# An own order for the last four steps of a windowed-attention stream, with the output inside it

## What was changed

The step loops end with step 29; the work of steps 30 to 33 is listed by hand for TensorE, ScalarE and VectorE. The scores, softmax, attention and projection of the last tile (29) go in two halves of 512 columns, and of each copy out of PSUM ScalarE takes the first half and VectorE the second. The last tile's keys are turned in R2, and their copies for a following tile are left out. In the last layer x is written to a buffer of its own, from which four tiles of the output are centred as soon as they are there, and the last tile alone; `finish` is gone.

```diff
-        stream(nc, z, a, t, loads)
-        finish(nc, z, t, out)
+        stream(nc, z, a, t, loads, out)
...
+            def turn_last_keys():
+                wait(pe, "k_rotated", LAST)
+                wait(pe, "values_in_sbuf", LAST)
+                transposes(KEYS_LAST, rotated_k, "k_transposed")
...
+                for p in range(4 * h, 4 * h + 4):
+                    for b in range(WPT):
+                        w = slice(b * WIN, (b + 1) * WIN)
+                        o = LAST % 2 * P + b * WIN
+                        mm = pe.matmul(SCORES[w, p * P:(p + 1) * P], queries_t[:, p, w], keys_t[:, p, :, o:o + K2], start=True, stop=True)
+                mm.then_inc(s["scores_made"], 1)
...
+            def ffn_out_last():
+                pe.wait_ge(loads["w2"], 16 * (layer(LAST) + 1))
+                for c in range(HC):
+                    wait(pe, "activations_made", LAST + c)
+                    mm = pe.matmul(FFN_LAST, w2[:, layer(LAST) % 2, c * DIM:(c + 1) * DIM], activated[:, c, :], start=(c == 0), stop=(c == HC - 1))
+                mm.then_inc(s["ffn_projected"], 1)
+
+            def finals():
+
+                pe.wait_ge(s["x_ready"], LAST + 1)
+                for g in range(4):
+                    mm = pe.matmul(FINAL[:, g * P:(g + 1) * P], x_last[0][:, g * P:(g + 1) * P], t["center"][:, :], start=True, stop=True)
+                mm.then_inc(s["final_made"], 1)
...
-                freed(("mid_added", i + 1), ("x_ready", i - 1), ("activations_made", i - 1))
+                if i + 1 < LAST:
+                    freed(("mid_added", i + 1))
+                else:
+                    freed(("x_ready", i - 1))
...
-            for n in range(FIRST_STEP, STEPS):
+            for n in range(FIRST_STEP, TILES):
...
+            turn_queries(LAST)
+            ffn_out(LAST - 3)
+            turn_attn(LAST - 1)
+            last_scores(0)
+            last_scores(1)
+            ffn_gate(LAST - 2)
+            project_attn(LAST - 1)
+            ffn_hidden(LAST - 2)
+            turn_last_probs(0)
+            centre(LAST - 1)
+            turn_last_probs(1)
+            attend_last(0)
+            variance(LAST - 1)
+            ffn_out(LAST - 2)
+            attend_last(1)
+            turn_last_attn(0)
+            ffn_gate(LAST - 1)
+            turn_last_attn(1)
+            project_last(0)
+            project_last(1)
+            ffn_hidden(LAST - 1)
+            centre(LAST)
+            variance(LAST)
+            ffn_out(LAST - 1)
+            ffn_gate(LAST)
+            ffn_hidden(LAST)
+            finals()
+            ffn_out_last()
+            last_final()
...
+            place_last_keys()
+            place_queries(LAST)
+            place_attn(LAST - 1)
+            gelu(LAST - 2)
+            last_exponentials(0)
+            last_exponentials(1)
+            place_last_probs()
+            square_mid(LAST - 1)
+            inverse_deviation(LAST - 1)
+            act.preload_act_table_set(GELU)
+            place_last_attn()
+            last_gates(LAST - 1)
+            act.preload_act_table_set(LN_EXP)
+            square_mid(LAST)
+            inverse_deviation(LAST)
+            act.preload_act_table_set(GELU)
+            last_gates(LAST)
...
+            subtract_last_maxima(0)
+            subtract_last_maxima(1)
+            add_attention(LAST - 1)
+            activate(LAST - 2)
+            sum_last_probs(0)
+            sum_last_probs(1)
+            dve.wait_ge(s["exp_sums"], LAST + 2)
+            dve.reciprocal(inv_prob_sum[:, :], prob_sum[:, :]).then_inc(s["sums_inverted"], 1)
+            place_last_probs()
+            norm_last_attn(0)
+            norm_mid(LAST - 1)
+            add_ffn(LAST - 2)
+            norm_last_attn(1)
+            place_last_attn()
+            add_attention(LAST)
...
+            sp.wait_ge(s["final_ready"], 4)
+            sp.dma_start(out[:, 0:4, :], Y[1].rearrange("p (g n) -> p g n", n=DIM)).then_inc(s["stored"], 16)
+            sp.wait_ge(s["last_ready"], 1)
+            sp.dma_start(out[:, 4, :], Y[0]).then_inc(s["stored"], 16)
+            sp.wait_ge(s["stored"], 32)
```

More of the change, by code:

```diff
@@ L879, in chunks, with stream @@
     release(nc, s)
-def stream(nc, z, a, t, loads):
+def stream(nc, z, a, t, loads, out):
     DIM, DH, HALF, HEADS, PAIRS, INNER, HC, LAYERS, TILES = z.DIM, z.DH, z.HALF, z.HEADS, z.PAIRS, z.INNER, z.HC, z.LAYERS, z.TILES
@@ L922, in stream @@
                                             "mid_sum", "mid_var", "mid_log", "mid_scale"))
+        final_var, final_log, final_scale = (sb("final_" + n, [P, 4]) for n in ("var", "log", "scale"))
+        last_var, last_log, last_scale = (sb("last_" + n, [P, 1]) for n in ("var", "log", "scale"))
         s = semaphores(nc, "s_", "biases_made biases_added out_made out_squared gated_made gated_summed gated_centred gated_squared out_var_made gated_var_made gated_v_made "
@@ L932, in stream @@
                        "mid_added mid_centred mid_squared variance_made variance_logged rstd_ready mid_normed "
-                       "gate_made gelu_made hidden_made activations_made ffn_projected")
+                       "gate_made gelu_made hidden_made activations_made ffn_projected "
+                       "final_made final_squared final_summed final_logged final_rstd final_ready last_made last_squared last_logged last_rstd last_ready stored")
         block = ctx.enter_context(nc.Block())
@@ L952, in stream @@
         BY_VECTOR = 2
+        LAST = TILES - 1
+        x_last = t["wqkv"][:, 0, :], t["wqkv"][:, 1, 0:P]
+        Y = t["wqkv"][:, 1, P:2 * P], t["wqkv"][:, 2, :]
+        FINAL, FINAL_LAST = R2[:, 0:4 * P], R0[:, 512:512 + P]
+        PROJECTED_LAST, FFN_LAST = R0[:, 0:P], R0[:, P:2 * P]
+        KEYS_LAST = R2
         NC1 = 2 * HC
@@ L965, in here, with half, x_of_last_layer @@
             return 0 <= n < TILES
+        def half(x, h):
+            return x[:, h * 512:(h + 1) * 512]
+        def x_of_last_layer(i, rows):
+            g = i % NT
+            return x_last[0][rows, g * P:(g + 1) * P] if g < 4 else x_last[1][rows, :]
         def halves_split(n):
@@ L1056, in turn_queries @@
                 wait(pe, "q_rotated", i)
-                freed(("k_in_sbuf", i), ("probs_in_sbuf", i - 1), ("maxima_subtracted", i - 1), ("q_in_sbuf", i - 1))
+                if i < LAST:
+                    freed(("k_in_sbuf", i))
+                else:
+                    wait(pe, "probs_in_sbuf", i - 1)
                 transposes(QUERIES_TURNED, rotated_q, "q_transposed")
@@ L1090, in attend, with last_scores @@
                 mm.then_inc(s["attn_made"], 1)
+            def turn_last_keys():
+                wait(pe, "k_rotated", LAST)
+                wait(pe, "values_in_sbuf", LAST)
+                transposes(KEYS_LAST, rotated_k, "k_transposed")
+            def last_scores(h):
+                if h == 0:
+                    wait(pe, "q_in_sbuf", LAST)
+                    wait(pe, "k_in_sbuf", LAST)
+                    wait(pe, "probs_in_sbuf", LAST - 1)
+                for p in range(4 * h, 4 * h + 4):
[4 more added lines that the diff above has]
+                mm.then_inc(s["scores_made"], 1)
@@ new lines, in turn_half, with turn_last_probs, attend_last @@
+            def turn_half(region, src, sig, h):
+                for p in range(4 * h, 4 * h + 4):
+                    mm = pe.transpose(region[:, p * P:(p + 1) * P], src[:, p * P:(p + 1) * P], ident[:, :])
+                mm.then_inc(s[sig], 1)
+            def turn_last_probs(h):
+                wait(pe, "exps_made", LAST + h)
+                turn_half(PROBS_TURNED, probs[:, :, :, :].rearrange("p c a k -> p (c a k)"), "probs_transposed", h)
+            def attend_last(h):
+                wait(pe, "probs_in_sbuf", LAST + h)
+                wait_by_window(pe, LAST)
+                wait(pe, "attn_in_sbuf", LAST - 1)
+                for p in range(4 * h, 4 * h + 4):
+                    for b in range(WPT):
+                        w = slice(b * WIN, (b + 1) * WIN)
+                        mm = pe.matmul(ATTENDED[w, p * P:(p + 1) * P], probs_t[:, p, w], window_values[:, LAST % 2, b, :, p * DH:(p + 1) * DH],
+                                       start=True, stop=True)
+                mm.then_inc(s["attn_made"], 1)
@@ new lines, in turn_last_attn, with project_last @@
+            def turn_last_attn(h):
+                wait(pe, "attn_normed", LAST + h)
+                turn_half(ATTN_TURNED, attn_out, "attn_transposed", h)
+            def project_last(h):
+                pe.wait_ge(loads["wo"], 16 * (layer(LAST) + 1))
+                wait(pe, "attn_in_sbuf", LAST + h)
+                for p in range(4 * h, 4 * h + 4):
+                    mm = pe.matmul(PROJECTED_LAST, wo[:, layer(LAST) % 2, p * DIM:(p + 1) * DIM], attn_out_t[:, p, :], start=(p == 0), stop=(p == PAIRS - 1))
+                if h == 1:
+                    mm.then_inc(s["attn_projected"], 1)
@@ L1092, in turn_attn, with last_final @@
```

(139 more changed lines are left out.)

## The program it belongs to

```python
# k, v, q: causal depthwise convolutions; a chunked memory of 16 steps; out = norm(...) * gate   (first part, not touched)
x = hidden + layernorm(memory(layernorm(hidden)))
y = layernorm(x)
for i in range(6):
    y = attn_layer(shift_tokens(y), Wqkv[i], q_scale[i], k_scale[i], Wo[i]) + y   # 16 heads of 64, windows of 32 and the one before
    y = ffn_layer(shift_tokens(y), ln_g[i], ln_b[i], W1[i], b1[i], W2[i], b2[i]) + y   # gelu gate, hidden width 341
return x + layernorm(y)
```

## Baseline

| | |
|---|---|
| median of 3 runs | 677.0 us (676.55 to 677.34) |
| the profiled execution | 677.77 us, span of its slowest core 675.9 us |
| spans of the 8 cores | 671.6 to 675.9 us |
| PE busy | 603.3 us (89%) |
| ACT busy | 550.5 us (81%) |
| DVE busy | 534.3 us (79%) |
| POOL busy | 516.2 us (76%) |

### Its profile

The page is one execution under the profiler, slowest core; times in us unless marked ns, Lnnn a source line. Parts: engine busy times, 40 slices in busy tenths (PEclk is TensorE's granted clock), DMA queues, the critical chain, the costliest instruction groups (busy, mean ns, idle before and its releaser), DMA issues. The chain is left out here.

```text
span 675.9 us, 18802 instructions; the slowest of 8 cores (671.6 to 675.9 us)
## 1 busy us (share of the span) xinstructions
PE 603.3 (89%) x7085; PEld 519.4 (77%) x7085; DVE 534.3 (79%) x1035; ACT 550.5 (81%) x942; POOL 516.2 (76%) x412
## 2 busy tenths in 40 slices
PE   3446898787899999999999999999999999999873
PEld 1334666585688888888888888888888888888763
DVE  5956768584788888888888888888898888888553
ACT  3877778414689999999999989999999999898756
POOL 2135666254599999999999999999999999999500
PEclk9755555656899999999999999999999999999996
DMA  2571240103323333343333533335333343222200
GB/s 54 103 147 32 75 149 26 43 1 79 79 66 100 88 81 80 79 124 94 80 81 82 142 84 79 85 84 141 78 78 89 82 107 72 67 70 69 64 13 21
DMA packets 45674, 53.43 MB, mean 79 GB/s; under 512 B 14576, under 2 KB 25104, under 8 KB 45456
## 3 DMA queue, kind: packets, MB, share of 16 engines
q1 hardware_dynamic: 45584, 52.23, 31.2%
HBM read 18.31 MB, written 0.33 MB: 28 GB/s over the span
## 5 line engine op out<-in xcount | busy, mean ns | idle before, releaser
L1592 POOL TENSOR_TENSOR rotated_k<-normed_k,scaled_tables 128x1024 f32<-128x1024 f32 x30 | 71.1, 2371 | 21.6 <-PE R L1014 12.5
L1596 POOL TENSOR_TENSOR normed_k<-normed_k,scaled_tables 128x1024 f32<-128x1024 f32 x30 | 73.5, 2450 | 0.1
L1226 ACT ACTIVATE keys_t<-R 64x1024 f32<-64x1024 f32 x60 | 61.1, 1019 | 14.5 <-PE R L1014 14.2
L1600 POOL TENSOR_TENSOR rotated_k<-rotated_k,normed_k 128x1024 f32<-128x1024 f32 x30 | 71.7, 2391 | 0.2
L1450 DVE TENSOR_TENSOR attn_out<-R,inv_prob_sum 128x1024 f32<-128x1024 f32 x30 | 36.7, 1225 | 41.1 <-PE R L1088 41.1
L1600 POOL TENSOR_TENSOR rotated_q<-rotated_q,normed_q 128x1024 f32<-128x1024 f32 x28 | 66.7, 2381 | 2.2
L1596 POOL TENSOR_TENSOR normed_q<-normed_q,scaled_tables 128x1024 f32<-128x1024 f32 x28 | 66.9, 2390 | 0.0
L1592 POOL TENSOR_TENSOR rotated_q<-normed_q,scaled_tables 128x1024 f32<-128x1024 f32 x28 | 66.2, 2364 | 0.5 <-DVE normed_q L1387 0.5
L1073 PE MATMUL R<-keys_t,queries_t 128*32 128x128 f32 x1920 | 60.3, 279 | 2.8 <-ACT queries_t L1218 2.2
L1102 PEld LDWEIGHTS b<-attn_out_t,wo 128*128 128x128 f32 x480 | 57.9, 191 | 3.5 <-issue 1.0
L1088 PE MATMUL R<-window_values,probs_t 128*32 128x128 f32 x1920 | 59.0, 275 | 0.9 <-ACT probs_t L1248 0.9
(11 more groups left out here) (299 smaller groups left out, 1785.4 us busy)
## 6 DMA issues: line engine op xcount, KB each, us to landing
window_values<-values_raw SPq DMA_DIRECT2D x480, 64.0 KB, 2.0
wqkv<-in_Wqkv SPq DMA_DIRECT2D x36, 256.0 KB, 3.1
wo<-in_Wo SPq DMA_DIRECT2D x6, 512.0 KB, 4.5
w<-in_W SPq DMA_DIRECT2D x1, 2304.0 KB, 11.3
window_values<-keys_t SPq DMA_DIRECT2D x4, 512.0 KB, 9.0
w<-in_W SPq DMA_DIRECT2D x6, 192.0 KB, 4.4
X<-in_hidden SPq DMA_DIRECT2D x2, 256.0 KB, 3.5
tab<-in_rotary SPq DMA_DIRECT2D x1, 320.0 KB, 5.2
```

The costliest lines, as they stand in the source:

```text
L1226: ins = act.activation(keys_t[rows, :, head, o:o + P], by_pair(KEYS_TURNED[rows, :]), ACT.Copy)
L1592: pool.tensor_tensor(Q4(rotated[:, :]), swapped(normed[:, :]), table(i % 2, c + 1), ALU.mult).then_inc(s[x + "_sin"], 1)
L1596: pool.tensor_tensor(Q4(normed[:, :]), Q4(normed[:, :]), table(i % 2, c), ALU.mult).then_inc(s[x + "_cos"], 1)
L1600: pool.tensor_tensor(rotated[:, :], rotated[:, :], normed[:, :], ALU.add).then_inc(s[x + "_rotated"], 1)
```

## A guess before measuring

The prediction took one chain of engines waiting for each other, not an engine, to bound the kernel's end. Savings of 6.4 (output) + 4.7 (scores and halves) + 1 (feed-forward) - 1 (store) = 11.1 us gave 666.0 us, range 663.0 to 669.5.

## Measured

Change in run time: -1.6%.

The changed kernel takes 667.08 us (665.66 to 667.46, 4 runs) against 677.17 us of before in the same rounds: ratio 0.9839, 95% interval 0.9816 to 0.9862, 10.1 us less. One execution of the experiment in which ScalarE copies both halves took 742.51 us, with a mean granted clock of 0.76 to 0.78 on cores 4 to 7 and about 0.90 on the others, and is left out of that experiment's figures.

The account below looks back on a forecast made before the run.

Parts of the forecast that it names:

- The output: End block after the last x: four of five tiles done during the last feed-forward; 2.1 us left of 8.5, saving 6.4.
- The last scores 1.7 us earlier: Before the last tile's scores: two key copies dropped (about 0.7 us), keys turned in another bank; scores start near 638.3.
- Halves: Last scores to last attention sum: masking, exponential and four copies overlap by halves, saving 3 us of 17.15.
- The last feed-forward part: 8.3 us after the last attention sum loses about 1: hidden product skips waiting for previous x, output product starts per chunk.
- The store: At the end: four tiles leave in one 256 KB transfer just ahead of the last, landing perhaps 1 us later.
- The way to a slower kernel: Granted clock falls to 0.6 over last 40 us, doubling matmuls; halves' fixed costs add; near 680 us; slower 0.02.

## Afterwards

### Why the prediction was right, and which of its terms were off

The forecast was 666.0 us in a range of 663.0 to 669.5; 667.08 us was measured. The main cause of the gain is that work which stood in a row at the very end was laid beside other work. Nearly half of it is the output: with the old output block put back behind the stream, and nothing else changed, the kernel took 671.93 us, 4.85 more. The rest is mostly the last tile's way: with its softmax and attention whole again the kernel took 668.97 us, 1.9 more, and with the last keys turned in the region of their queries the last scores started 2.2 us later. The time of the softmax and attention rests on TensorE's clock as well, and no term of the forecast held a gain from the clock.

- *The output, forecast 6.4 us off the path.* The mechanism was right, the size 1 us too large. The block's 8.5 us were read on the profiled core; on the seven others it took 7.36 us. On the profiled core TensorE's granted clock was 0.50 from the start of the block, and its 20 matmuls and their way to ScalarE took 2.56 us, where a core at full clock took 1.44. What is left behind the last x is 1.93 us (2.1 forecast), so 5.4 us are saved on most cores (7.36 - 1.93).
- *The last scores 1.7 us earlier, through another region and two dropped key copies.* 1.93 us were measured, but the step put 0.7 of it down to the copies, and that part failed. With the two copies put back, and the keys still turned in another region than the queries, the scores started at the same time (14.01 us after those of the tile before, against 14.00). With the keys back in the queries' region, and the copies left out, they came at 16.2 us. With the regions apart the queries' turn waits for GpSimd's rotation, not for the keys to be copied out, and two more copies fit ahead of it. What dropping the copies would be worth in the shared region was not tried: there they did stand on the way (in the kernel before, the queries are turned 0.14 us after the last of them).
- *Halves, forecast 3 us between the last scores and the attention sum.* At an equal clock 2.2 to 2.3 us (17.26 whole, 14.94 in halves; the new order alone gives nothing there). In five of eight cores of the kernel before there were 1.6 us more to gain: TensorE idled 2.39 us behind VectorE's softmax passes, its granted clock was then 0.55 over 3.6 us, and its products up to the turned probabilities took 1.6 to 1.8 times as long (0.83 us became 1.49). By the Trainium skill ("TensorE: Matmul & The Clock Gate", What's actually happening) the clock has two levels, 1.2 and 2.4 GHz, and goes by how busy the engine has lately been. The rows agree on two levels, 0.50 and 1.00, and the falls came right behind idle time. Of the 24 cores profiled with the tile whole 14 had a fall between the last scores and the attention sum, 11 of them behind that wait of 2.39 us; of the 40 with halves none.
- *The last feed-forward part, about 1 us.* From the last attention sum to the end of the last x it is 8.29 us before, 7.36 in the new order with the output outside, and 7.71 with it inside. Of the two reasons given, one held: the output product starts 0.50 us after VectorE begins the three chunks of the activation (656.96 and 657.46), where it was 1.01 us (662.78 and 663.79 before). The other did not: the hidden product's wait for the x of the tile before is still in the program. That x is there 3.74 us after the attention sum instead of 4.52, and so the 0.23 us that TensorE waited for it are gone. What the output takes back, 0.35 us, was not in the sum: VectorE sums the output squares (658.18 + 0.69) just before it adds the last x at 658.78, though TensorE's product had ended at 658.37.
- *The store, forecast 1 us later.* From the last result to the end it is 2.4 to 2.7 us, 2.0 before: 0.5 us. The 256 KB transfer took 2.1 us to land, and the 64 KB one behind it, which lands last, 1.9, where the 64 KB ones of before took 1.5. By "DMA: Bandwidth & Descriptors" of the Trainium skill (Anatomy of one DMA), which fits 2.0 us plus the bytes at 436 GB/s on GpSimd's path, an estimate for the two sizes would be 2.6 and 2.15 us. SyncE's transfers of 2.1 and 1.5 us here were faster, and 0.6 us apart where the estimate has 0.45.
- *The way to a slower kernel, a clock at half over the last 40 us.* It did not come; it went the other way, with a granted clock of 1.00 on every core over the 18 us up to the last attention sum. No run shows by itself that the denser work is the reason.

At a full clock the sum is 1.9 (scores) + 2.2 (halves) + 0.6 (feed-forward) + 5.4 (output) - 0.5 (store) = 9.6 us, on a core with one fall of the clock in the kernel before about 11; the measured 10.1 lies between. That it came so near the forecast's 11.1 is in part luck: the terms were 1.5 us too large in sum, and the falls of the clock, which no term held, gave some of it back. That VectorE copies the second halves is no part of the gain: with ScalarE doing both the kernel took 666.43 us.

### What to carry to other kernels

A pipeline's last steps have no next tile to hide behind, so what stands in a row there can count in full: take the final norm of all but the last tile into the last tile's own waits, and cut that tile so that the engines overlap within it. Before giving a duration of the tail to a forecast, read it on all cores; the slowest one may have it at half the clock. When a wait looks like a copy's, see which region of PSUM is shared: here 1.9 us came from turning keys and queries in separate regions, and once they were apart two more copies of the keys cost nothing.

### What was not expected

Behind a wait of TensorE of 2.39 us inside the tail, five of eight cores got a granted clock near a half over the next 3.6 us and the other three did not, for the same program and the same wait. The length of one wait does not settle it. In the new order with the last tile whole, a wait of 1.81 us at that place was followed by a fall on none of eight cores, but three of them fell later, behind waits of 0.57 and 1.21 us. With the output put back behind the stream three of eight fell at its start, behind waits of 0.84 and 1.07 us. Between the last scores and the last attention sum, with halves, no wait was over 1.40 us and none of 40 cores fell. Why some cores fall and others do not was not tried.
